# Moving GpSimd's side work and one weight mix to other stages of a two-layer vision tower

**Trace summary.** The page is one execution under the profiler, slowest core; times in us unless marked ns, Lnnn a source line. Parts: engine busy times, 40 slices in busy tenths (PEclk is TensorE's granted clock), DMA queues, the critical chain, the costliest instruction groups (busy, mean ns, idle before and its releaser), DMA issues.

```text
span 314.2 us, 5426 instructions
## 1 busy us (share of the span) xinstructions
PE 261.2 (83%) x2117; PEld 202.3 (64%) x2117; DVE 199.8 (64%) x376; ACT 135.1 (43%) x258; POOL 96.0 (31%) x137
## 2 busy tenths in 40 slices
PE   3999899832987968788978953859679999999996
PEld 2888777621776856666856942547545747788885
DVE  0286787998798868587399899886778630001111
ACT  1022468640465666479775810471144264440000
POOL 1042135366070011133314453674243191000000
PEclk9999999995597999999999995887887999999999
DMA  7998006100000000000015373000300000000111
GB/s 195 418 364 234 2 0 175 65 31 2 2 5 2 5 2 2 0 2 1 0 14 120 136 99 36 2 0 10 123 0 0 2 0 1 2 0 33 35 47 37
DMA packets 10340, 17.31 MB, mean 55 GB/s; under 512 B 1868, under 2 KB 7500, under 8 KB 9804
## 3 DMA queue, kind: packets, MB, share of 16 engines
q1 hardware_dynamic: 10316, 16.97, 18.2%
HBM read 13.69 MB, written 1.18 MB: 47 GB/s over the span
## 4 chain that ended last, share of the span: by engine, by line
PE 50%; DVE 27%; ACT 10%; issue 7%; POOL 4%; DMA 1%; SPq 0%; ACTq 0%; DVEq 0%; POOLq 0%
PE wide L1105 10%; PE rows L1127 10%; PE rows L720 5%; DVE inv_rows L496 4%; PE turn L720 3%; PE wide L961 3%; DVE region_r L422 3%; PE rows L1039 2%; PE wide L893 2%; DVE region_r L420 2%; PE wide L1028 1%; PE wide L769 1%; DVE region_x L401 1%; DVE stat L329 1%; DVE region_x L519 1%
## 5 line engine op out<-in xcount | busy, mean ns | idle before, releaser
L624 DVE TENSOR_TENSOR u<-rows,h 128x256 f32<-128x256 f32 x9 | 3.8, 424 | 53.9 <-PE rows L1127 53.9
L1105 PE MATMUL wide<-xT,w_up 128*128 128x320 f32 (+1 forms) x96 | 34.5, 506 | 0.6 <-ACT xT L1144 0.6
L1137 ACT ACTIVATE u<-h,shift,rstd 128x256 f32<-128x256 f32 x36 | 19.3, 591 | 33.8 <-POOL shift L1419 33.8
L1127 PE MATMUL rows<-region_e,region_h 128*128 128x256 f32 x144 | 31.2, 379 | 0.0
L1127 PEld LDWEIGHTS rows<-region_e,region_h 128*128 128x128 f32 x144 | 27.4, 190 | 3.8
L1413 POOL TENSOR_SCALAR rs<-mv 128x2 f32<-128x2 f32 (+2 forms) x15 | 4.4, 291 | 71.7 <-DVE mv L330 71.5
L1105 PEld LDWEIGHTS wide<-xT,w_up 128*128 128x128 f32 x96 | 18.3, 197 | 11.5 <-issue 6.2
L961 PE MATMUL wide<-xT,region_v 128*128 128x288 f32 x88 | 23.2, 409 | 2.7 <-DVE region_r L489 2.1
L1376 ACT ACTIVATE region_h<-wide,up_bias 128x512 f32<-128x512 f32 (+1 forms) x16 | 11.8, 739 | 21.8 <-PE wide L1105 21.8
L961 PEld LDWEIGHTS wide<-xT,region_v 128*128 128x128 f32 x88 | 16.3, 190 | 7.5 <-issue 2.9
L720 PE MATMUL rows<-region_w,region_x 128*128 128x256 f32 x60 | 16.5, 440 | 5.0 <-DMA region_w<-in_w_tok 5.0
(11 more groups left out here) (201 smaller groups left out, 596.3 us busy)
## 6 DMA issues: line engine op xcount, KB each, us to landing
region_x<-in_x SPq DMA_DIRECT2D x9, 384.0 KB, 10.7
out<-u SPq DMA_DIRECT2D x9, 128.0 KB, 1.7
region_e<-in_w_exp SPq DMA_DIRECT2D x1, 1028.0 KB
w_up<-in_w SPq DMA_DIRECT2D x1, 1024.0 KB, 8.3
region_e<-in_w SPq DMA_DIRECT2D x1, 1024.0 KB, 11.0
region_e<-in_ssm SPq DMA_DIRECT2D x1, 1024.0 KB
region_x<-region_e SPq DMA_DIRECT2D x8, 128.0 KB, 3.2
region_e<-in_w_con SPq DMA_DIRECT2D x1, 1024.0 KB, 4.8
```

The source lines that it names most:

```text
L1105: ins = mm(bank, w_up[:, k, m * P:m * P + P], xT[:, k, t0 + q * size:t0 + (q + 1) * size], start=k == 0, stop=k == DC - 1)
L1127: ins = mm(rows[j % 2][:, 0:D], h2[:, m, j * P:j * P + P], con_w[:, m, :], start=m == 0, stop=m == HC - 1)
L1137: inc(act.activation(u[:, j, :], h[:, j, :], ACT.Identity, bias=shift[:, j:j + 1], scale=rstd[:, j:j + 1]), "lnq_x" if s == 1 else "ln_x")
```

**Starting point.**

| what | before |
|---|---|
| median of 3 runs (lowest to highest) | 313.79 us (313.35 to 315.62) |
| the profiled execution: its time, its span | 316.03 us, 314.2 us |
| PE busy, share of the span | 261.2 us, 83% |
| DVE busy | 199.8 us, 64% |
| ACT busy | 135.1 us, 43% |
| POOL busy | 96.0 us, 31% |
| chain that ended last: PE, DVE, ACT, issue, POOL | 50%, 27%, 10%, 7%, 4% |

**Task.**

```python
h  = patches @ W.T + b
h += attention(layernorm(h))      # 16 heads of 16, rotary q and k, causal, over 36 tokens
h += bit_ffn(layernorm(h))        # ternary w1, depthwise convolution of 3 taps over tokens,
                                  # silu, 8-bit rows, ternary w2; hidden width 1024
h += ssm(layernorm(h))            # circulant state update, done in the frequency domain, skip D*u
h += butterfly_ffn(layernorm(h))  # W_exp, 10 butterfly stages, gelu, 10 stages, W_con
```

**Modification.** POOL's program is put in another order. The two mixing matrices come after the first and the second group of deviations of the first layer norm, during the embedding. The path products become a generator: the first four steps run after POOL's first convolution unit, the fifth and the sixth after its second and third. The bias row follows its fifth unit, the skip diagonals its sixth, the folded bias its eighth and last (before: its seventh). PE's `butterfly_up` and ACT's copies for it come one unit later (units 9 to 12). PE's `mix_con` comes after `project(2)`, and ACT's copies for it after `scale_evacuate(1)`. `PATHS_AFTER` is keyed by the count of POOL's units. DVE's path products are the same instructions as before.

```diff
-UP_AFTER = {HC + i: (2 * i, 2 * i + 2) for i in range(4)}
+PATHS_AFTER = {0: 4, 1: 1, 2: 1}
+UP_AFTER = {HC + 1 + i: (2 * i, 2 * i + 2) for i in range(4)}
...
-        def paths(engine, done, bufs, table, ups):
+        def paths(engine, step, done, bufs, table, ups):
...
                 if s < LOGB - 1:
-                    engine.wait_ge(S[done], inc(ins, done))
+                    engine.wait_ge(S[step], inc(ins, step))
+                else:
+                    inc(ins, done)
                 cur = new
                 at_f += 2 * n
-            return ins
+                yield s
...  PE
             for i in range(4):
                 mix_up_turn(i)
-            for i in range(4):
-                mix_con(i)
             magnitude_turn(1)
             project(0)
             project(1)
             scale_rows(1)
             project(2)
+            for i in range(4):
+                mix_con(i)
             magnitude_turn(2)
...  ACT
                 mix_up_evacuate(i)
+            scale_evacuate(1)
             for i in range(4):
                 mix_evacuate(i)
-            scale_evacuate(1)
...  POOL
-            deviations(0)
-
-            for i in range(2 * G):      # qk_cos
...
+            deviations(0, [0])
             pool.wait_ge(S["ld_vecs"], 16)
             mix_matrix(0, mix_up[:, :, :, :], "xm_up")
+            deviations(0, [1])
             mix_matrix(1, mix_down[:, :, :, :], "xm_down")
-
+            deviations(0, [2, 3])
+
+            for i in range(2 * G):      # qk_cos
...
-            pool.wait_ge(S["ld_rows"], 48)
-            inc(pool.tensor_tensor(con_bias[:, 0, :], con_bias[:, 0, :], con_bias[:, 1, :], ALU.add), "pool")
-            for c in range(DC):
-                ins = pool.tensor_tensor(skip_dg[:, c, :], ident, d_row[:, c * P:c * P + P], ALU.mult)
-            inc(ins, "skip_ok")
-            pool.wait_ge(S["ld_up"], 16 * (1 + LOGB))
-            pool.wait_ge(S["o_ps"], FIRST + 1)
-            inc(paths(pool, "pool", up_t, up_tab, True), "bf_t")
+            def bias_row(): ...         # the first two lines above
+            def skip_diagonals(): ...   # the next three
...
             deviations(1)
+            up_paths = paths(pool, "pool", "bf_t", up_t, up_tab, True)
             for k, n in enumerate(POOL_UNITS):
...
-                if k == pool_units_before(2 * HC) - 2:
+                if k == 0:
+                    pool.wait_ge(S["ld_up"], 16 * (1 + LOGB))
+                    pool.wait_ge(S["o_ps"], FIRST + 1)
+                for _ in range(PATHS_AFTER.get(k, 0)):
+                    next(up_paths)
+                if k == 4:
+                    bias_row()
+                if k == 5:
+                    skip_diagonals()
+                if k == pool_units_before(2 * HC) - 1:
                     unit_bias()
```

More of the change, by code:

```diff
@@ L619, in dve_program @@
             dve.wait_ge(S["ld_down"], 16 * LOGB)
-            inc(paths(dve, "dve", down_u, down_tab, False), "dbf_u")
+            for _ in paths(dve, "dve", "dbf_u", down_u, down_tab, False):
+                pass
             for j in range(NT):
@@ L1419, in deviations @@
                     inc(pool.tensor_tensor(shift[:, lo:hi], rs[:, 1, lo:hi], rstd[:, lo:hi], ALU.mult), "ln_rstd")
-            deviations(0)
-            for i in range(2 * G):
[L1424 to L1429, removed]
             def mix_matrix(i, dst, done):
@@ L1442, in mix_matrix @@
                 inc(pool.tensor_tensor(dst, v.broadcast_to(shape), m.broadcast_to(shape), ALU.mult), done)
+            deviations(0, [0])
             pool.wait_ge(S["ld_vecs"], 16)
             mix_matrix(0, mix_up[:, :, :, :], "xm_up")
+            deviations(0, [1])
             mix_matrix(1, mix_down[:, :, :, :], "xm_down")
+            deviations(0, [2, 3])
+            for i in range(2 * G):
+                pool.wait_ge(S["qk_raw"], i + 1)
+                if i >= 2:
+                    pool.wait_ge(S["rope"], i - 1)
+                inc(pool.tensor_tensor(qk_cos[i % 2].rearrange("p c (i t) -> p (c i) t", t=T),
+                                       qk_raw[i % 2].rearrange("p c (i t) -> p (c i) t", t=T),
+                                       cos_t.unsqueeze(1).broadcast_to([P, 2 * GI, T]), ALU.mult), "qk_cos")
             def bias_stage(k, out, lo, weights, z):
@@ L1465, in unit_bias, with bias_row, skip_diagonals @@
                 inc(pool.tensor_tensor(up_bias[:, :], zb[:, 0, :], up_b, ALU.add), "bf_zz")
-            pool.wait_ge(S["ld_rows"], 48)
-            inc(pool.tensor_tensor(con_bias[:, 0, :], con_bias[:, 0, :], con_bias[:, 1, :], ALU.add), "pool")
-            for c in range(DC):
-                ins = pool.tensor_tensor(skip_dg[:, c, :], ident, d_row[:, c * P:c * P + P], ALU.mult)
-            inc(ins, "skip_ok")
-            pool.wait_ge(S["ld_up"], 16 * (1 + LOGB))
-            pool.wait_ge(S["o_ps"], FIRST + 1)
-            inc(paths(pool, "pool", up_t, up_tab, True), "bf_t")
+            def bias_row():
+                pool.wait_ge(S["ld_rows"], 48)
+                inc(pool.tensor_tensor(con_bias[:, 0, :], con_bias[:, 0, :], con_bias[:, 1, :], ALU.add), "pool")
+            def skip_diagonals():
+                for c in range(DC):
+                    ins = pool.tensor_tensor(skip_dg[:, c, :], ident, d_row[:, c * P:c * P + P], ALU.mult)
+                inc(ins, "skip_ok")
             deviations(1)
+            up_paths = paths(pool, "pool", "bf_t", up_t, up_tab, True)
             for k, n in enumerate(POOL_UNITS):
```

**Estimate beforehand.** The prediction took DVE, stretched beside POOL, as the main bound from rotary step to first attention steps. Of 5.1 us saved there it counted 4.5, less 1 in the convolution: net 3.5, giving 310.3 us, range 307.8 to 313.3.

**After the run.** The kernel now needs 1.0% less time.

The changed kernel took 312.12 us (median of 5 executions, 310.82 to 316.13), the kernel before 315.62 us beside it (313.35 to 315.87). The ratio is 0.9895, with a 95% interval from 0.985 to 0.994: about 3.3 us faster.

A forecast was written before the change was run, and what follows sets the result against it.

The forecast's parts named there:

- DVE waits for POOL: Rotary step to first attention steps: stretched DVE operations end as POOL's operation ends; 0.76 us alone becomes 1.30 or 2.62.
- each of the three: Softmax subtraction beside a mixing matrix (1.30 us) and last path product (2.62), rotary product beside the second matrix (2.47).
- two stretched operations: By the rotary step: softmax subtraction and rotary product, each beside a mixing matrix, lose 0.5 and 1.7 us.
- smaller neighbours: Rotary step and attention: smaller DVE operations stretching in the same two places, about 1 us together.
- About 2.2 us: Attention: 1.9 us from the softmax subtraction beside the last path product, plus part of the smaller operations' 1 us.
- 4.5 of the 5.1 us: Rotary step and attention: 5.1 us saved on DVE's chain, 4.5 counted because attention also passes through PE and ACT.
- the term that was mis-sized: Convolution, quantising of the last token group: the fifth and sixth path steps fall there, charged 1 us.
- The prediction's way to the other side: Convolution: quantising waits out both late path steps, POOL's units and upward fold slip, attention's gain mostly lost; about 315 us.
- The folded bias and the downward mix: Both stand beside DVE's chain, not on it: nothing either way.

**Why the prediction was right, with errors that cancelled.**

**The cause of the gain.** The kernel is 3.3 us faster mainly because POOL's two mixing matrices, with the bias row and the skip diagonals, no longer run beside the end of the rotary step, where DVE is the chain. That stage went from 47.60 to 44.63 us. With the matrices alone put back the kernel took 314.97 us, 0.9975 of the kernel before, against 311.38 us for the changed kernel beside it. With the path products alone put back it kept its gain (310.49 us).

**What goes with the clock, and was not in the prediction.** At the same mean granted clock the two kernels lie closer. At 0.945 the changed kernel took 311.67 to 312.12 us (three executions) and the kernel before 312.75 to 313.70 (eight, on another chip), 1.3 us apart by the medians; at 0.929 they do not differ (316.03 and 316.13 against 315.25 to 316.77 us). So 2 of the 3.3 us or more came with executions at a higher clock. What is left goes with the matrices too: with them alone put back four executions at 0.940 took 313.78 to 315.06 us, and the kernel before took 312.99 to 314.03 at that clock (seven). A part of the higher clock is the change's own doing: between 60 and 90 us, where PE stands idle at the end of the rotary step and then runs at the lower level (0.50 of full, 1.2 GHz), the granted clock was 0.72 to 0.77 in the three traces with the matrices at that place and 0.83 in the five without. No run shows what the rest is.

**DVE waits for POOL: right.** The prediction read stretched DVE operations as waits for a POOL operation. It said that they end as POOL's operation ends; the rows of the kernel before have each of the three end 0.62 us after it (the rotary product at 74.09 us, the mixing matrix at 73.47), which fits a wait first and most of the 0.76 us of work behind it. In the convolution of the changed kernel two scale operations that take 0.61 us together when alone take 1.35 and 2.47 us, 3.74 in all: the first ends just after a POOL add that runs to 142.92 us, the second just after a path product that runs to 145.32. In attention of the kernel before, beside path products, a reduce (0.75 us) and a pair of operations that read PSUM (0.82 us) keep their length. The Trainium skill, page "SBUF — State Buffer", section "Who interferes with whom", says that the two engines share one pair of ports, that whoever has it keeps it for a whole instruction, and that a reduce never contends; this case's traces agree, with 0.75 us for a reduce beside a path product.

**The rotary step: right.** 0.5 and 1.7 us from two stretched operations, and most of "about 1 us" of smaller neighbours, were forecast there; 2.97 us came.

**Attention: right in size.** About 2.2 us were forecast. In one pair of traces the stage fell from 51.80 to 49.60 us, in a second pair from 50.62 to 49.55. With the path products alone put back it took 50.02 us at a granted clock of 0.92, where the run with only the matrices put back took 48.32 at the same clock. That is 1.1 to 2.2 us. The granted clock of PE blurs it by as much as the effect itself: without path products in it the stage took 47.36 us at 0.95 and 49.55 at 0.88. So whether it was right to count only 4.5 of the 5.1 us of rotary step and attention together stays open: 4.0 us came in the second pair.

**The convolution: the term that was mis-sized.** The fifth and sixth path steps were to cost 1 us in the quantising of the last token group; they cost 2.86 us (18.84 to 21.70). The forecast named the place and charged too little; in fact two operations in a row each waited for a different long POOL operation. With just those two steps moved further back, by two units and by one, the stage took 18.84 us and the kernel 308.77 us, 0.9817 of before. The prediction's way to the other side, a quantising that waits out the late steps and hands back attention's gain, is therefore what happened at this place; its 315 us did not come, because the rotary step's gain stayed.

**Not counted.** From the end of that quantising to the second of the three row-maximum reduces over the first half of the tokens the kernel before took 13.59 us and the changed one 12.72 (145.90 to 158.62), with the first 16 MATMULs there at 3.88 us in both. The kernel before has 0.87 us of PE's upward fold on its chain there, and the changed one, whose fold starts one unit later, has none. With the path products back in attention the stretch is 12.72 us too, so they are not the reason; no run moved the fold alone, so this is read from the traces and not shown.

**The folded bias and the downward mix: right together, wrong apart.** They were to do nothing, and the projection takes 11.23 and 11.19 us. But the later bias delays W_con's load, and the later mix is what keeps PE from waiting for it: with the mix alone put back the stage took 14.54 us and the kernel 315.87 us, 1.0053 of before.

**How the sum came out.** The forecast difference was 3.5 us and the measured one 3.3. The mechanism was right, but the agreement of the net is luck: 1.9 us were too little charged in the convolution, and against that stood the 0.9 us not counted and the higher clock of the executions compared. The forecast time of 310.3 us was taken from a kernel before at 313.79 us; beside the changed kernel, which took 312.12, it took 315.62.

**What to carry to other kernels.**

Side work for POOL cost here what it took from DVE, and only where DVE was on the chain; so look for a stage paced by PE, such as the embedding here, and not for POOL's idle time. When such work is split into steps, lay each step against the DVE operations that stretch beside POOL (here scalings and two-input products within SBUF, not reduces and not operations that read PSUM), and count one wait for each of them that can meet a POOL operation, not one for all. Before calling two moves neutral, follow what each one releases: here a bias held back a load, and a second move hid it. And compare executions at the same granted clock before taking a difference of 1% for the work saved.

**What the runs showed of the hardware.**

- Between back-to-back POOL operations DVE got in one operation: two scale operations of 0.61 us together took 1.35 and 2.47 us beside two POOL operations of 1.38 and 2.44 us.
- The same program differs from execution to execution by more than some of the terms: the 16 MATMULs of two convolution units took 5.57 us in one trace of the changed kernel and 3.88 in another. The granted clock of the stretch from there to the first reduces was 0.88 of full in the one and 1.00 in the other, though PE had waited 3.52 and 3.54 us just before.
